# A mixture-of-experts gate as six 16-bit matmuls instead of two in fp32

### What is the reference?

```python
x = x + adj @ (layernorm(x) * W)                 # adj 3327 x 3327, x 3327 x 256
n = layernorm(x)
gate_scores = n @ Wg + bg                        # Wg 256 x 8
topk_scores, topk_idx = top_k(gate_scores, 2)
topk_weights = softmax(topk_scores)
h = relu(n @ W1[e] + b1[e])                      # only the two chosen experts count
x = x + sum over the two of topk_weights * (h @ W2[e] + b2[e])
```

### Which lines change?

The copy of the turned row that ScalarE makes is now fp16 (the high half), and VectorE subtracts it from the turned row in PSUM to give a low half in fp16. The gate's weights are scaled and split once, in the second tile, into an fp16 high and low half. The gate multiplies high by high, high by low and low by high for each of the two blocks of 128. The scores are scaled back in the instruction that adds the bias. TensorE waits for the low half before the gate and before the next turn of a row.

```diff
+        wg16 = sb("wg16", [P, 2, KD, E], f16)
...
+        nT16 = x1T[:, :, :].rearrange("p k n -> p (k n)").bitcast(f16).rearrange("p (v k n) -> p v k n", v=2, k=KD)
+        turned_ps = small[:, 0:D].rearrange("p (k n) -> p k n", k=KD)
...
-                    nc.scalar.activation(x1T[:, :, :], small[:, 0:D].rearrange("p (k n) -> p k n", k=KD),
-                                         ACT.Copy).then_inc(nT_rdy, 1)
+                    nc.scalar.activation(nT16[:, 0, :, :], turned_ps, ACT.Copy).then_inc(nT_hi, 1)
...
-                                nc.vector.tensor_scalar(wgs[:, :, :], wgs[:, :, :], 1.0 / S_X, None, ALU.mult) \
+                                nc.vector.tensor_scalar(wgs[:, :, :], wgs[:, :, :], S_W, None, ALU.mult) \
                                     .then_inc(wg_rdy, 1)
+                                dve.wait_ge(wg_rdy, 1)
+                                nc.vector.tensor_copy(wg16[:, 0, :, :], wgs[:, :, :]).then_inc(wg_rdy, 1)
+                                dve.wait_ge(wg_rdy, 2)
+                                nc.vector.tensor_tensor(wg16[:, 1, :, :], wgs[:, :, :], wg16[:, 0, :, :],
+                                                        ALU.subtract).then_inc(wg_rdy, 1)
...
+                            if g == 5 and not first:
+                                gate_low(i - 1)
...
+                def gate_low(i):
+
+                    dve.wait_ge(nT_hi, i + 1)
+                    nc.vector.scalar_tensor_tensor(nT16[:, 1, :, :], turned_ps, 1.0, nT16[:, 0, :, :], ALU.mult,
+                                                   ALU.subtract).then_inc(nT_lo, 1)
...
-                    nc.vector.tensor_tensor(score[:, :], scores_ps, bgs[:, :], ALU.add).then_inc(sc_rdy, 1)
+                    nc.vector.scalar_tensor_tensor(score[:, :], scores_ps, 1.0 / (S_X * S_W), bgs[:, :], ALU.mult,
+                                                   ALU.add).then_inc(sc_rdy, 1)
...
                 which(0, 0)
                 positions(NT - 2, 0)
+                gate_low(NT - 1)
...
-                    need(pe, nT_rdy, i)
+                    need(pe, nT_lo, i)
...
-                        pe.wait_ge(wg_rdy, 1)
-                    pe.wait_ge(nT_rdy, i + 1)
+                        pe.wait_ge(wg_rdy, 3)
+                    pe.wait_ge(nT_lo, i + 1)
                     for k in range(KD):
-                        last = nc.tensor.matmul(scores_ps, x1T[:, k, :], wgs[:, k, :], start=(k == 0),
-                                                stop=(k == KD - 1))
+                        for n, (xv, wv) in enumerate(((0, 0), (0, 1), (1, 0))):
+                            last = nc.tensor.matmul(scores_ps, nT16[:, xv, k, :], wg16[:, wv, k, :],
+                                                    start=(k == 0 and n == 0), stop=(k == KD - 1 and n == 2))
```

More of the change, by code:

```diff
@@ L169, in gnn_moe @@
         x_halves = x_rows.bitcast(f16)
-        nT_done, nT_rdy, gate_done = sem("nT_done"), sem("nT_rdy"), sem("gate_done")
+        nT_done, nT_hi, nT_lo, gate_done = sem("nT_done"), sem("nT_hi"), sem("nT_lo"), sem("gate_done")
         sc_rdy, top_rdy, gap_rdy, ix_rdy, e_rdy, hot_rdy, both_rdy = [
```

### What does the profiler show before the change?

The page is one execution under the profiler, slowest core; times in us unless marked ns, Lnnn a source line. Parts: engine busy times, 40 slices in busy tenths (PEclk is TensorE's granted clock), DMA queues, the critical chain, the costliest instruction groups (busy, mean ns, idle before and its releaser), DMA issues.

```text
span 664.6 us, 18781 instructions
## 1 busy us (share of the span) xinstructions
PE 626.5 (94%) x5314; PEld 519.6 (78%) x5315; DVE 444.9 (67%) x1262; ACT 308.6 (46%) x562; POOL 289.0 (43%) x301
## 2 busy tenths in 40 slices
PE   1699999999999999999997989999999999999994
PEld 1588999999999999999985757776777777677772
DVE  5756566576665765757778776776776767786771
ACT  3757677676776743343341333333342333333331
POOL 3665655655556523122133434344443344344343
PEclk9899999999999999999997999999999999999998
DMA  8579778887877746456236545353443354344332
GB/s 284 164 262 337 258 269 305 272 291 241 294 277 266 279 170 224 172 178 203 72 69 154 110 66 71 53 77 60 65 74 62 57 79 69 58 75 73 56 55 32
DMA packets 84205, 103.54 MB, mean 156 GB/s; under 512 B 46093, under 2 KB 76363, under 8 KB 80843
## 3 DMA queue, kind: packets, MB, share of 16 engines
q1 hardware_dynamic: 71962, 85.78, 41.9%
q0 software_dynamic: 12064, 17.18, 14.4%
q10 hardware_dynamic: 144, 0.13, 0.1%
HBM read 74.36 MB, written 22.71 MB: 146 GB/s over the span
## 4 chain that ended last, share of the span: by engine, by line
PE 86%; DVE 4%; DMA 4%; issue 2%; ACT 2%; POOL 1%; SPq 0%; DVEq 0%; POOLq 0%
PE acc L1081 30%; PE tp L1185 23%; PE acc L1200 14%; PE tp L1066 10%; PE acc L1202 7%; DMA adj_in<-in_adj_dram 2%; PE small L1102 1%; DMA w2s<-in_x_dram 1%; DVE wst L835 1%; PE small L1093 1%; DVE hid L989 1%; ACT w2s L473 1%; DMA out_dram<-adj_in,zi 1%; DVE adj_in L982 1%; POOL x_rows L625 0%
## 5 line engine op out<-in xcount | busy, mean ns | idle before, releaser
L1081 PE MATMUL acc<-hid,adjT 128*128 128x256 f16 x2028 | 248.9, 274 | 0.0
L1081 PEld LDWEIGHTS acc<-hid,adjT 128*128 128x128 f16 x2028 | 197.8, 99 | 22.0
L870 DVE SCALAR_TENSOR_TENSOR adjT<-tp,adjT 128x640 f16<-128x640 f32 (+1 forms) x156 | 114.3, 733 | 78.1 <-ACT adjT L494 74.2
L1185 PE MATMUL tp<-adj_in,w1s 128*128 128x256 f16 (+1 forms) x1488 | 163.7, 267 | 2.5 <-issue 2.5
L1185 PEld LDWEIGHTS tp<-adj_in,w1s 128*128 x1488 | 139.3, 98 | 26.1 <-issue 4.3
L1200 PE MATMUL acc<-w2s,hid 128*128 x456 | 149.9, 379 | 4.0 <-issue 4.0
L695 POOL DMA_INDIRECT out_dram<-adj_in,zi x62 | 98.0, 1580 | 97.9 <-ACT adj_in L559 79.1
L494 ACT ACTIVATE adjT<-tp 128x640 f16<-128x640 f32 (+1 forms) x156 | 98.2, 630 | 79.7 <-PE tp L1066 79.1
L1202 PE MATMUL acc<-w2s,hid 128*128 x456 | 124.3, 273 | 0.0
L1066 PE MATMUL tp<-ident,adj_in 128*128 128x128 f32 x676 | 101.4, 277 | 20.0 <-DMA adj_in<-in_adj_dram 11.5
L545 ACT ACTIVATE hid<-adj_in 128x512 f16<-128x512 f32 x124 | 76.1, 628 | 82.5 <-DVE adj_in L982 81.0
(11 more groups left out here) (140 smaller groups left out, 421.9 us busy)
## 6 DMA issues: line engine op xcount, KB each, us to landing
adj_in<-in_adj_dram SPq DMA_DIRECT2D x24, 1663.5 KB, 9.0
wst<-in_L_ffn_W_dram SPq DMA_DIRECT2D x32, 512.0 KB, 4.3
adj_in<-in_L_ffn_b_dram SPq DMA_DIRECT2D x31, 128.0 KB, 3.5
out_dram<-xin SPq DMA_DIRECT2D x26, 128.0 KB, 3.0
xin<-in_x_dram SPq DMA_DIRECT2D x25, 128.0 KB, 2.3
x_rows<-x_rows SPq DMA_DIRECT2D x8, 260.0 KB
x_rows<-w1s POOLq DMA_DIRECT2D x7, 260.0 KB, 5.4
adj_in<-in_adj_dram SPq DMA_DIRECT2D x1, 1455.6 KB, 8.8
```

The source lines that it names most:

```text
L870: nc.vector.scalar_tensor_tensor(adjT[:, g % NBUF, 1, 0:nb * P], tp[g % 2][:, 0:nb * P], S_ADJ, adjT[:, g % NBUF, 0, 0:nb * P], ALU.mult, ...
L1081: last = nc.tensor.matmul(acc[s][:, 0, :], adjT[:, g % NBUF, av, b * P:(b + 1) * P], hid[:, blk, hv, :], start=(blk == 0 and n == 0), stop ...
L1185: last = nc.tensor.matmul(h_ps[c // 2][:, c % 2, slots], w, xT[:, s, xv, k, slots], start=(k == 0 and n == 0), stop=(k == KD - 1 and n == 2))
```

### How long did it take before?

| what | before |
|---|---|
| median of 3 executions | 663.4 us (663.09 to 664.82) |
| profiled execution, time | 666.35 us |
| profiled execution, span | 664.6 us |
| TensorE matmuls busy | 626.5 us (94%) |
| VectorE busy | 444.9 us (67%) |
| ScalarE busy | 308.6 us (46%) |
| GpSimd busy | 289.0 us (43%) |
| TensorE's share of the chain that ended last | 86% |
| granted TensorE clock, mean | 0.988 of full speed |

### What was expected?

The prediction took TensorE to bound the half with the gate; about 0.19 us saved a tile, times 26 tiles, is 4.9 us, and 663.4 less 4.9 gives 658.5 us, with a range of 657.0 to 661.5.

### What happened to the run time?

Faster: a run takes 0.71% less time than it did.

The changed kernel took 660.26 us (median of 5 executions, 658.46 to 661.35) beside 664.14 us of the kernel before (663.09 to 664.98). The ratio is 0.9929, with a 95% interval of 0.9916 to 0.9943: a gain of 0.7%, or 3.8 to 5.6 us. The two medians alone differ by 3.9 us, near the lower end of this interval; the ratio stands for 4.7.

A forecast was written before the change was run, and what follows sets the result against it.

The forecast's parts named there:

- TensorE sets the pace there: In the half with the gate, 45 to 345 us, TensorE waits 0.2 us in all, so its savings shorten the kernel.
- The price of a small matmul: On TensorE, the ranks' two 16-bit matmuls of the gate's shape take 0.05 us, 0.025 each; six are 0.15 to 0.18 us.
- loads that would stand in a row without cover: In the six-matmul gate, more weight loads follow each other with no long matmul before to hide behind; estimate 0.15 to 0.18 us.
- gain of 0.19 us a tile: On TensorE, six 16-bit matmuls replace the 0.36 us fp32 gate; times 26 tiles the gain is 4.9 us.
- The strongest way to the other side: Gate matmuls go at 0.10 us per weight load, six take 0.6 us, kernel 669.6 us; slower by over 0.3%: chance 0.05.
- VectorE's new instruction: About 0.4 us in VectorE's idle 1.81 us after ScalarE's copy, done 0.8 us before the gate, not delaying adj's low half.
- The second half is the same work, begun earlier: After the half with the gate, the work stays the same and only starts earlier; no separate size given.
- The sum: Whole kernel: 663.4 less 4.9 gives 658.5 us, range 657.0 to 661.5.

### Why was the prediction right, and where it was off?

The measured outcome, 0.7% less (664.14 to 660.26 us, ratio 0.9929 with 0.9916 to 0.9943), has one main cause: TensorE, which all but never waits while the rows go through the gate, spends 0.155 us on a gate instead of 0.365, and saves 0.21 us in each tile, 5.3 us over the 25 distances from gate to gate. With the two fp32 matmuls put back and all the rest of the change kept, the kernel took 664.81 us, ratio 0.9993 (0.9979 to 1.0006).

- That TensorE sets the pace there, and what its stream loses the kernel loses: this held. From gate to gate it went from 11.985 to 11.773 us, by 0.212, just what the gate lost. With two, six and eighteen small matmuls in the gate the ratios were 0.989, 0.993 and 1.004. It did not hold for the 26th gate, which falls into the second half: there TensorE waits for VectorE, 0.48 us before and 0.88 after, and the saving is lost in this wait.
- The price of a small matmul, read off the two of the ranks as 0.025 us: this held for every count from two to thirty, though each has its own load of weights. The prediction added something for loads that would stand in a row without cover, and said 0.15 to 0.18 us for six; the gate came to 0.155, so that its gain of 0.19 us a tile was too small and is 0.21. Times 26 that is 5.4 us instead of 4.9; the 25 that count give 5.3. The Trainium skill, page "TensorE: Matmul & The Clock Gate", section "Wait — 56ns, not 53.3ns?", has a floor of about 25 ns from start to start however few the columns; the trace agrees with 0.025. The same page's section "LDWEIGHTS (loading the stationary operand)" has a formula that comes to some 107 ns for 128 columns of weights, an estimate; the loads' own records last 0.096 us, but as the price of a load in a row of matmuls the runs don't bear it out, since thirty loads and thirty matmuls took 0.76 us.
- The strongest way to the other side, 0.10 us for each small matmul because its recorded weight load lasts that long: it didn't happen. The load's duration of 0.10 us is not its price here: the loads overlap, six of them from the first's start to the last's end in 0.31 us.
- VectorE's new instruction: 0.42 us where about 0.4 was forecast, in the idle time after ScalarE's copy, done 0.82 us before the gate where 0.8 was forecast, and free as far as can be told, as the kernel with the fp32 matmuls and this instruction took 664.81 us beside 664.9.
- "The second half is the same work, begun earlier": this is the step that was too simple. The work is the same and its time isn't. From the last gate to the end the profiled executions took 317.2 us before and 315.05 after, and 313.45 with twelve small matmuls in the gate. At the start of the second half TensorE idles 3 to 4 us, then gets the lower clock, near 1.2 GHz, for a stretch that differs from kernel to kernel and run to run (48 matmuls of 5.40 us took 6.89 to 8.32 us), and it pauses once more, for 0 to 2.9 us. With twelve small matmuls the time was the same as with six (660.48 us beside 660.32), though the gates cost 4 us more; in the two traces the second half gave 2.9 us of it back.
- The sum: from 663.4 less 4.9 it gave 658.5 us, and 660.26 was measured, in the upper part of the forecast range of 657.0 to 661.5. Of the 1.8 us between them 0.7 is the base, which came out at 664.14 with two more executions. The medians lie 3.9 us apart and not 5.3. Where the other 1.4 us went is not shown: in the profiled pair the second half became shorter, not longer, and the interval of the ratio, 3.8 to 5.6 us of gain, holds 5.3 too.

Why the fp32 pair was so dear: two fp32 matmuls are four records, 0.09 us from start to start, and six in 16 bits are six of 0.025. Their loads' records last 0.19 and 0.096 us. The same page of the Trainium skill, section "Weight-path perf modes — Fast Weight Load (FWL) and DoubleRow", has a fast load of weights for 128 columns of any type but fp32; the rows agree in the direction, and no run here parts the load from the number of passes.

### What carries over to other kernels?

- Read the price of a small matmul from start to start of what follows it, not from its duration or its load's: here the durations are 0.17 and 0.10 us, and the price is 0.025. In a stage that TensorE bounds, an fp32 matmul of few columns is a candidate for three 16-bit ones even though they are more instructions, if another engine has idle time at the right place for the split.
- A saving counts only where the engine is the one that is waited for: 25 of the 26 gates gave 0.21 us each, and the last, behind which TensorE waits for VectorE, gave nothing.
- Before giving an engine more work, look for the idle stretch between its input being there and its result being due, in each tile; the busy share alone (67% here) says neither yes nor no.
- A saving in one stage is to be checked by landmarks in the two traces, stage by stage: a stage that the change all but leaves alone moved by 2 to 4 us here, where the change was worth 5.

### What did the runs show of the hardware that was not expected?

VectorE can be held up by GpSimd. With thirty small matmuls in the gate the instruction that adds two 128 x 8 operands, both from SBUF, took 1.98 us instead of 0.17 when a GpSimd instruction of 2.14 us had begun 0.18 us before it, and ended when that one ended. In the changed kernel the same two pass each other by 0.23 us (an early tile, its timeline):

```profile
108.40 0.17 DVE L967 TENSOR_TENSOR both<-hot 128x8 bf16<-128x8 f32 x1
108.50 0.82 DVE L872 SCALAR_TENSOR_TENSOR adjT<-tp,adjT 128x640 f16<-128x640 f32 x1
108.80 2.14 POOL L649 TENSOR_TENSOR w2s<-wst,w2s 128x1024 f32 x1 [1.57 <-ACT w2s L541]
```

The low half of adj, which takes one operand from PSUM, runs beside GpSimd without a loss (0.82 us). The Trainium skill, page "SBUF — State Buffer", section "Who interferes with whom", says that a VectorE instruction with two SBUF inputs contends with a GpSimd instruction that reads SBUF, and calls the lock on the shared ports exclusive; the trace with thirty matmuls agrees, 1.98 against 0.17 us. A gate that was 0.6 us longer was enough to bring the two together in 15 tiles, and cost 15 us beyond its own price.

TensorE's clock fell where its work came in short pieces: in the kernel before TensorE was busy for 3.3 of 5 us in the stretch from 350 to 355 us, still at 2.4 GHz, and was granted 0.53 of the full speed, near 1.2 GHz, from 355 to 360.
